# Latent attention: query rows laid out by head in three blocks, with two half-width latent-query products side by side

**Trace summary.** The page is one execution under the profiler, slowest core; times in us unless marked ns, Lnnn a source line. Parts: engine busy times, 40 slices in busy tenths (PEclk is TensorE's granted clock), DMA queues, the critical chain, the costliest instruction groups (busy, mean ns, idle before and its releaser), DMA issues. The chain is left out here.

```text
span 1430.0 us, 24926 instructions
## 1 busy us (share of the span) xinstructions
PE 1259.5 (88%) x9098; PEld 827.5 (58%) x9098; DVE 823.0 (58%) x1799; ACT 545.5 (38%) x1257; POOL 530.2 (37%) x605
## 2 busy tenths in 40 slices
PE   7999999838593587799999987599999999899998
PEld 4868769536352344467777766345555555344487
DVE  5363654548137657667676523577777774743343
ACT  4554736133122277666766431044343451000000
POOL 3453635541643267575686411232223211500000
PEclk9999999858597599999999977799999999999999
DMA  3010044723896300221312110110000205533100
GB/s 129 23 37 15 22 148 164 245 99 139 246 234 215 102 18 16 38 40 24 50 28 28 25 25 1 64 37 21 21 21 21 71 1 162 183 106 99 33 8 22
DMA packets 163367, 106.57 MB, mean 75 GB/s; under 512 B 88128, under 2 KB 153000, under 8 KB 161984
## 3 DMA queue, kind: packets, MB, share of 16 engines
q1 hardware_dynamic: 155104, 88.31, 22.0%
q0 software_dynamic: 4496, 13.33, 3.0%
q10 hardware_dynamic: 3664, 3.55, 0.8%
HBM read 84.16 MB, written 22.35 MB: 74 GB/s over the span
## 5 line engine op out<-in xcount | busy, mean ns | idle before, releaser
L2757 PE MATMUL la_banks<-la_xe,la_f_w 128*128 128x512 f32 x348 | 153.1, 598 | 3.7 <-DVE la_xe L3135 3.7
L2118 DVE SCALAR_TENSOR_TENSOR dh_front<-dh_pj,df_conv,dh_front 128x510 f32<-128x510 f32 x144 | 107.4, 746 | 76.0 <-ACT dh_front L1857 72.2
L3298 POOL TENSOR_TENSOR la_area<-la_area 128x512 f32<-128x512 f32 x48 | 60.3, 1280 | 180.8 <-DVE la_area L2978 160.4
L2757 PEld LDWEIGHTS la_banks<-la_xe,la_f_w 128*128 128x128 f32 x348 | 66.0, 192 | 84.9 <-issue 84.9
L2561 PE MATMUL la_banks<-xT,la_area 128*128 128x512 f32 x192 | 90.5, 610 | 10.7 <-DMA la_area<-latent 10.7
L343 POOL TENSOR_TENSOR wa_qkT<-wa_t_cos,wa_t_sin 128x512 f32<-128x512 f32 x40 | 50.8, 1270 | 97.2 <-DVE wa_t_sin L317 97.2
L3135 DVE TENSOR_TENSOR la_xe<-xT,la_area 128x1024 f32<-128x1024 f32 x29 | 52.8, 1835 | 56.3 <-PE la_banks L2757 49.8
L2875 ACT ACTIVATE la_area<-la_banks,la_nmax 128x256 f32<-128x256 f32 x128 | 59.0, 475 | 58.6 <-DVE la_nmax L2987 58.6
L347 POOL TENSOR_TENSOR mw_gu<-mw_gu,const 128x384 f32<-128x384 f32 x64 | 63.6, 1000 | 29.9 <-ACT mw_gu L364 29.9
L3318 POOL TENSOR_TENSOR la_o_rstd<-la_o_var,la_minus_half 128x1 f32<-128x1 f32 x8 | 6.4, 805 | 166.0 <-DVE la_o_var L3197 166.0
L2561 PEld LDWEIGHTS la_banks<-xT,la_area 128*128 128x128 f32 x192 | 35.3, 193 | 50.1 <-issue 38.5
(11 more groups left out here) (593 smaller groups left out, 3018.0 us busy)
## 6 DMA issues: line engine op xcount, KB each, us to landing
placed<-mw_rows SPq DMA_DIRECT2D x8, 768.0 KB, 9.9
mw_gu<-in_L_ffn_w_gate SPq DMA_DIRECT2D x16, 384.0 KB
mw_gu<-in_L_ffn_w_up SPq DMA_DIRECT2D x16, 384.0 KB
mw_d<-in_L_ffn_w_down SPq DMA_DIRECT2D x16, 384.0 KB, 9.6
mw_rows<-placed SPq DMA_DIRECT2D x8, 768.0 KB, 5.4
la_area<-w_table POOLq DMA_DIRECT2D x6, 1024.0 KB, 11.9
pairs<-me_picked SPq DMA_DIRECT2D x7, 704.0 KB
mw_gu<-in_L_xattn_pairs SPq DMA_DIRECT2D x4, 1024.0 KB, 20.1
```

Of the source, the lines that this page charges most:

```text
L2118: dve.scalar_tensor_tensor(dst, src[:, :, 0:SEQ - j], conv[:, a, m, D_CONV - 1 - j:D_CONV - j], dst, ALU.mult, ALU.add).then_inc(tapped, 1)
L2757: mm = pe.matmul(acc[c][m], f_w[n % SLOTS][:, m, k, :], xe[(n - U) % RING][:, k, :], start=first and k == 0, stop=last and k == KC - 1)
L3298: pool.tensor_tensor(qrot[:, c, n, :], prod[:, c, 2 * n, :], prod[:, c, 2 * n + 1, :], ALU.add).then_inc(rotated, 1)
```

**Starting point.**

- median of 3 runs: 1438.49 us (1435.69 to 1439.11)
- profiled execution: 1431.81 us, span 1430.0 us
- busy over the span: PE 88%, DVE 58%, ACT 38%, POOL 37%
- from the first query product to the last latent query: about 916 to 1155 us
- L2977, L2978, L2980 to L2982, rotation products on DVE: 0.68 to 0.69 us each, whether of 128 or of 64 partitions
- L3298, rotation sums on POOL: 1.28 us each
- L2998, softmax division on DVE, a group of four: 1.14 us at the least
- L2561, four PE instructions of 128x512 (one query block) in a row: 1.88 us
- L2616, eight PE instructions, 64 weight columns each, 256 wide, in halves of the array by turns: 1.08 us
- L2632, four PE instructions, 128 weight columns each, 256 wide: 1.03 to 1.13 us

**Computes.**

```python
B, S, L = (2, 128, 128)      # the shapes that arrive: 4 batches of 256 queries and 256 keys
DIM_Q, H, K, D_C, D_CQ, R = (256, 16, 128, 64, 192, 64)

def _rotate_half(x):
    half = x.shape[-1] // 2
    return jnp.concatenate([-x[..., half:], x[..., :half]], axis=-1)

def _apply_rope(x, sin, cos):
    return x * cos + _rotate_half(x) * sin

q_hk = (hidden_q @ Wq.T).reshape(Bv, Sv, H, K)
q_big = jnp.einsum('bshk,hkq->bshq', q_hk, w_kc_q)
q_big = _apply_rope(q_big, sin_q[None, :, None, :], cos_q[None, :, None, :])
kv_r = _apply_rope(kv_c, sin_k[None], cos_k[None])
q_r = jnp.einsum('bshq,hqr->bhsr', q_big, W_qr)
k_r = jnp.einsum('bld,hdr->bhlr', kv_r, W_kr)
scores = jnp.einsum('bhsr,bhlr->bhsl', q_r, k_r)
attn = jax.nn.softmax(scores, axis=-1)
ctx_c = jnp.einsum('bhsl,bld->bhsd', attn, kv_r)
ctx_lat = jnp.einsum('bhsd,hkd->bhsk', ctx_c, w_kc_kv)
ctx = ctx_lat.transpose(0, 2, 1, 3).reshape(Bv, Sv, H * K)
return ctx @ Wo.T
```

**Change tried.** The rows of a pair are laid out by head. Block 0 holds rows 0:96 and 160:192 of head 0, block 1 rows 96:160 of both heads, block 2 rows 64:96, 160:192 and 0:64 of head 1. Block 0 then needs only the 64 weight columns of head 0 and block 2 only those of head 1: `latent_queries` has two products with 64 columns, on separate halves of the output partitions, and one full product for block 1, in place of three full ones. The partner of a row now stands in another block or at another partition, so the sine products are cut by partner: a half takes 4, 3 and 4 DVE instructions for its three blocks, where it took 2, 2 and 3. GpSimd waits for all three blocks before the second and third sum; before, the second sum waited for two blocks. When the weights are absorbed, two 192-column products per 128 input rows take the place of three, and ACT has four copies for `mabs` in place of three. The host lays the weight columns out accordingly.

```diff
-                bank = kp[:, k, 0:384].rearrange("p (n c) -> p n c", n=3)
-                first = w_kcq[:, 0, :].rearrange("p (n c) -> p n c", n=2)
-                second = w_kcq[:, 1, :].rearrange("p (n c) -> p n c", n=2)
-                w0, w1 = w_q[:, 0, P * k:P * k + P], w_q[:, 1, P * k:P * k + P]
-                pe.matmul(bank[:, 0:2, 0:X_HALF], w0, first, start=True, stop=True)
-                pe.matmul(bank[:, 0:2, X_HALF:P], w1, second[:, :, 0:32], start=True, stop=True)
-                pe.matmul(kp[:, k, 256:384].rearrange("p (n c) -> p n c", n=2), w1, second[:, :, 32:X_HALF], start=True, stop=True)
+                for h in range(2):
+                    pe.matmul(kp[:, k, X_CQ * h:X_CQ * h + X_CQ], w_q[:, h, P * k:P * k + P], w_kcq[:, h, :], start=True, stop=True)
...
-                act.copy(m3[0:X_HALF, 0:2, 0:CTX], heads[0:X_HALF, :, 0:CTX])
-                act.copy(m3[X_HALF:P, 0:2, CTX:P], heads[X_HALF:P, :, CTX:P])
-                act.copy(m3[:, 2, CTX:P], kt[:, 0, 256 + CTX:384]).then_inc(l_copied, 1)
+                act.copy(m3[:, 0, 0:CTX], kt[:, 0, 0:CTX])
+                act.copy(m3[0:CTX, 1, 0:CTX], kt[0:CTX, 0, P:P + CTX])
+                act.copy(m3[CTX:P, 1, CTX:P], kt[CTX:P, 0, P + CTX:2 * P])
+                act.copy(m3[:, 2, CTX:P], kt[:, 0, 2 * P + CTX:3 * P]).then_inc(l_copied, 1)
...
-                    for n in range(3):
-                        mm = pe.matmul(po, mabs[i % 2][:, n, :], qrot[:, c, n, :], start=(n == 0), stop=(n == 2))
-                    mm.then_inc(qc_done, 1)
+                    pe.matmul(po[0:CTX, :], mabs[i % 2][:, 0, 0:CTX], qrot[:, c, 0, :], start=True, stop=False)
+                    pe.matmul(po[CTX:P, :], mabs[i % 2][:, 2, CTX:P], qrot[:, c, 2, :], start=True, stop=False)
+                    pe.matmul(po, mabs[i % 2][:, 1, :], qrot[:, c, 1, :], start=False, stop=True).then_inc(qc_done, 1)
...
+                PARTNERS = [((0, 64, 3, 0), (64, 32, 1, 96), (96, 32, 1, 64)), ((0, 64, 1, 0), (64, 64, 5, 64)), ((64, 64, 3, 64), (0, 32, 5, 32), (32, 32, 5, 0))]
+
                 def rope(i, c, n):
                     dve.wait_ge(qb_done, 6 * i + 3 * c + n + 1)
                     if i >= 1:
                         dve.wait_ge(rotated, 6 * (i - 1) + 3 * c + 3)
-                    if n < 2:
-                        cos, sin = (("x_cos0", "x_sin1"), ("x_cos1", "x_sin0"))[n]
-                        dve.tensor_tensor(by_two(prod[:, c, 2 * n, :]), by_two(qb[:, n, :]), table(cos), ALU.mult)
-                        ins = dve.tensor_tensor(by_two(prod[:, c, 3 - 2 * n, :]), by_two(qb[:, n, :]), table(sin), ALU.mult)
-                    else:
-                        dve.tensor_tensor(by_two(prod[:, c, 4, :]), by_two(qb[:, 2, :]), table("x_cos2"), ALU.mult)
-                        dve.tensor_tensor(by_two(prod[0:CTX, c, 5, :]), by_two(qb[CTX:P, 2, :]), table("x_sin2", CTX, P), ALU.mult)
-                        ins = dve.tensor_tensor(by_two(prod[CTX:P, c, 5, :]), by_two(qb[0:CTX, 2, :]), table("x_sin2", 0, CTX), ALU.mult)
+                    dve.tensor_tensor(by_two(prod[:, c, 2 * n, :]), by_two(qb[:, n, :]), table(f"x_cos{n}"), ALU.mult)
+                    for lo, size, slot, to in PARTNERS[n]:
+                        ins = dve.tensor_tensor(by_two(prod[to:to + size, c, slot, :]), by_two(qb[lo:lo + size, n, :]), table(f"x_sin{n}", lo, lo + size), ALU.mult)
                     ins.then_inc(rope_done, 1)
...
-                            pool.wait_ge(rope_done, 6 * i + 3 * c + max(n, 1) + 1)
+                            pool.wait_ge(rope_done, 6 * i + 3 * c + min(n + 2, 3))
                             if n == 0 and i >= 1:
                                 pool.wait_ge(qc_done, 2 * (i - 1) + c + 1)
                             pool.tensor_tensor(qrot[:, c, n, :], prod[:, c, 2 * n, :], prod[:, c, 2 * n + 1, :], ALU.add).then_inc(rotated, 1)
```

More of the change, by code:

```diff
@@ L46, with pair_table_angles @@
 F_E, F_H = 16, 128
+def pair_table_angles(dim):
+    f = np.float32
+    iv = (f(1.0) / np.power(f(10000.0), (np.arange(0, dim, 2, dtype=f) / f(dim)))).astype(f)
+    return np.repeat((np.arange(SEQ, dtype=f)[:, None] * iv[None, :]).astype(f), 2, axis=1).T
 def constants():
@@ L73, in constants @@
     parts["lower16"] = np.repeat(row % 32 >= 16, 1, 1)
[L75 to L85, removed]
+    j = np.arange(X_CQ)
+    angle, partner = pair_table_angles(X_CQ), (j + X_HALF) % X_CQ
+    turn = np.where(j[:, None] < X_HALF, np.sin(angle[partner]), -np.sin(angle[partner]))
+    for n, rows in enumerate((np.r_[0:X_HALF, 160:X_CQ], np.r_[X_HALF:160, X_HALF:160], np.r_[64:X_HALF, 160:X_CQ, 0:64])):
+        parts[f"x_cos{n}"], parts[f"x_sin{n}"] = np.cos(angle[rows]), turn[rows]
+    small = pair_table_angles(CTX)
     parts["k_cos"] = np.concatenate([np.cos(small)] * 2, 0)
@@ L574, in _ @@
                 act.copy(wabs.rearrange("p (k n) -> p k n", k=KC), kp[:, :, 0:384])
-                heads, m3 = kt[:, 0, 0:256].rearrange("p (n c) -> p n c", n=2), mabs.rearrange("p (n c) -> p n c", n=3)
-                act.copy(m3[0:X_HALF, 0:2, 0:CTX], heads[0:X_HALF, :, 0:CTX])
-                act.copy(m3[X_HALF:P, 0:2, CTX:P], heads[X_HALF:P, :, CTX:P])
-                act.copy(m3[:, 2, CTX:P], kt[:, 0, 256 + CTX:384]).then_inc(l_copied, 1)
+                m3 = mabs.rearrange("p (n c) -> p n c", n=3)
+                act.copy(m3[:, 0, 0:CTX], kt[:, 0, 0:CTX])
+                act.copy(m3[0:CTX, 1, 0:CTX], kt[0:CTX, 0, P:P + CTX])
+                act.copy(m3[CTX:P, 1, CTX:P], kt[CTX:P, 0, P + CTX:2 * P])
+                act.copy(m3[:, 2, CTX:P], kt[:, 0, 2 * P + CTX:3 * P]).then_inc(l_copied, 1)
                 act.wait_ge(mo_done, 1)
@@ L854, in absorb @@
                     for k in range(KC):
[L855 to L860, removed]
+                        for h in range(2):
+                            mm = pe.matmul(tp[:, k, X_CQ * h:X_CQ * h + X_CQ], w_q[:, h, P * k:P * k + P], w_kcq[:, h, :], start=True, stop=True)
                     mm.then_inc(wabs_done, 1)
@@ L988, in _ @@
                 for n in range(OTHERS):
-                    m3, heads2 = pw[n % 2][:, 768:1152].rearrange("p (n c) -> p n c", n=3), ht[:, 0, 0:256].rearrange("p (n c) -> p n c", n=2)
+                    m3 = pw[n % 2][:, 768:1152].rearrange("p (n c) -> p n c", n=3)
                     act.wait_ge(wabs_done, n + 1)
@@ L994, in _ @@
                     act.wait_ge(mabs_done, n + 1)
-                    act.copy(m3[0:X_HALF, 0:2, 0:CTX], heads2[0:X_HALF, :, 0:CTX])
-                    act.copy(m3[X_HALF:P, 0:2, CTX:P], heads2[X_HALF:P, :, CTX:P])
-                    act.copy(m3[:, 2, CTX:P], ht[:, 0, 256 + CTX:384])
+                    act.copy(m3[:, 0, 0:CTX], ht[:, 0, 0:CTX])
+                    act.copy(m3[0:CTX, 1, 0:CTX], ht[0:CTX, 0, P:P + CTX])
+                    act.copy(m3[CTX:P, 1, CTX:P], ht[CTX:P, 0, P + CTX:2 * P])
+                    act.copy(m3[:, 2, CTX:P], ht[:, 0, 2 * P + CTX:3 * P])
                     act.copy(pw[n % 2][:, 1152:1408], ht[:, 1, 0:DIM]).then_inc(pw_kept, 1)
@@ L3341, in build, with by_head @@
         latent_and_mixture(nc, env, a, latent, pairs, w_table, out)
[L3344 to L3348, removed]
+def by_head(w):
+    first = np.r_[0:X_HALF, 160:X_CQ, X_HALF:160]
+    second = np.r_[X_HALF:160, 64:X_HALF, 160:X_CQ, 0:64]
+    return np.stack([w[0::2][:, :, first], w[1::2][:, :, second]], 1).reshape(w.shape)
 def pair_rows(Wq, w_kc_q, W_qr, W_kr, w_kc_kv, Wo):
@@ L3354, in pair_rows @@
     low = lambda w: np.concatenate([w, np.zeros((X_H // 2, P - X_R, w.shape[2]), w.dtype)], 1)
-    return np.concatenate([heads(Wq.reshape(X_H, X_K, DIM)), heads(w_kc_q), low(pair_columns(W_qr.transpose(0, 2, 1))),
+    return np.concatenate([heads(Wq.reshape(X_H, X_K, DIM)), heads(by_head(w_kc_q)), low(heads(by_head(W_qr.transpose(0, 2, 1)))),
                            low(heads(W_kr.transpose(0, 2, 1))), heads(w_kc_kv), heads(Wo.T.reshape(X_H, X_K, DIM))], 2)
```

**After the run.** Run time went up by 3.6%.

| | before | after |
|---|---|---|
| median of 10 runs each | 1435.21 us | 1486.01 us |
| ratio (95% interval) | | 1.0355 (1.0337 to 1.0373) |
| profiled execution, its span | 1431.81 us, 1430.0 us | 1489.17 us, 1487.1 us |
| first query product | 915.71 us | 923.14 us |
| from there to the end of the span | 514.3 us | 564.0 us |

The kernel became 50.8 us slower, 3.55%. Ahead of the first query product the two versions differ only in how the weights are absorbed. So profiles are compared from that product on, and there the difference is 49.7 us.

A forecast was written before the change was run, and what follows sets the result against it. The prediction took TensorE as the bound before and the order of VectorE's and GpSimd's work as the bound after. 28 us over seven periods, about 4.5 us for the first pair, less 0.9 us: about +32 us, 1470 us, range 1459 to 1479.

The forecast's parts named there:

- a chain of VectorE and GpSimd: From the row maxima through the rotation products to GpSimd's sum: their order, not busy time, would push a pair beyond 32.2 us.
- the chain at 4.0 us more a pair: Steady pair, between second groups of latent queries: 4.8 - 0.4 + 1.3 - 0.9 - 0.8, about 4.0 us; 28 us over seven periods.
- seven of the eight added products: VectorE's stretch from row maxima to last rotation product: seven new products cost 4.8 us, about 0.4 us filling a wait.
- the shorter group of latent queries: TensorE's latent queries: the shorter group brings VectorE's row maxima 0.9 us forward in each pair.
- The later sum: GpSimd's second rotation sum now comes behind VectorE's last rotation product, adding 1.3 us a pair.
- the slack: Between the end of GpSimd's add and the second latent queries: 0.8 us, subtracted from the added time a pair.
- The shift between the two softmax divisions: VectorE's softmax divisions: the first grows from 1.46 towards 2.58 us, the second falls from 2.58 towards 1.5 us: nothing net.
- a third off a group of latent queries: TensorE's latent queries: each group loses about 0.86 of 2.74 us, twice a pair, so 1.7 us.
- The 4.5 us for the first pair: First pair, already bound by VectorE: eight products and a sum put its second latent queries back by about 4.5 us.
- the 0.46 us: First pair before the change: its last sum follows the products by 0.46 us, taken as showing VectorE the bound.
- strongest way to the other side: VectorE's idle time, 7.7 us a pair, absorbs its new work; TensorE stays bound, 14 us faster, 1425 us; faster: chance 0.04.
- The tail: The end of the kernel, after the periods: it gives 0.9 us back.

**Why the prediction was wrong.**

The forecast was 1470 us, within 1459 to 1479, slower by about 32 us. Measured were 1486.0 us, slower by 50.8. The direction and the mechanism of the slower chain were right; the size was not, because one term was left out and the first period was priced like the later ones.

**The main cause.** The new layout cuts the sine products into more pieces, 22 rotation products a pair in place of 14, and each piece costs VectorE 0.69 us whether it covers 128, 64 or 32 partitions. Six of the eight added ones stand in VectorE's stretch from a pair's row maxima to its last product, behind which GpSimd's sums and TensorE's latent queries wait; that stretch grew from 16.0 to 20.1 us. With the products back to 14 (on wrong rotation partners) and all the rest of the change kept, the kernel took 1435.7 us, 1.0013 of before (0.9998 to 1.0028): the loss is gone. With the products cut alone, in the kernel before, it took 1479.2 us.

**What held.** The forecast said that TensorE was the bound before: it was busy for all 32.20 us of a steady pair. It said that the order would make a chain of VectorE and GpSimd the bound, though either engine's busy time fitted below 32.2 us. That held too: VectorE has 30.0 us of work in a pair of 37.8 us, and TensorE waits 3.0 us for the last sum.

**A sum that came out right with wrong terms.** The forecast put the chain at 4.0 us more a pair. With TensorE's wait filled by products whose result is thrown away, the clock stayed at 1.00 and a pair took 36.2 us, 4.0 us more than before. Its terms were off, though, and cancelled. It laid seven of the eight added products behind the row maxima and priced them at 4.8 us less 0.4; the rows show six, and 4.1 us. It let the shorter group of latent queries bring the maxima 0.9 us forward; it was 0.6 us. The later sum was put at 1.3 us and added 1.2, the slack at 0.8 us and was that: 4.1 - 0.6 + 1.2 - 0.8 is about 4.0 again. The shift between the two softmax divisions, taken as nothing net, was nearly that: the first went from 1.46 to 2.45 us, the second from 2.58 to 1.44 us.

**The step that failed: the clock.** The forecast priced TensorE's work at its speed of before and put nothing for what follows an idle stretch, though a chain 4.0 us longer than TensorE's old work implies one. TensorE stood idle for 3.0 us in each steady pair, and the latent queries after it ran at the lower clock: 3.5 us for a group that took 2.06 us elsewhere in the same pair, at a granted clock of 0.58. Filling the wait gave back 1.6 us a pair and 9 to 11 us of the kernel, and 1475.5 us would have been within the range. Ahead of the second pair's second group the wait was 4.6 us and the lower clock lasted for about 6 us.

**The second miss: the first period.** A period runs from the second group of latent queries of one pair to that of the next. The forecast took 4.0 us for all seven. The first grew by 8.2 us (26.8 to 35.0), and by 6.6 us (to 33.4) with the waits filled. The kernel before shows the reason in two rows:

```profile
936.16 1.22 DVE L2987 TENSOR_REDUCE la_nmax<-la_banks 128x4 f32<-128x1024 f32 x1 [5.65 <-PE la_banks L2592]
...
959.03 2.84 PE L2576 MATMUL la_banks<-la_area 128*128 128x512 f32 x6 [0.76 <-POOL la_area L3298]
```

In this period VectorE's chain starts at the maxima of 936.16 us, ahead of all the pair's products, so all eight added ones lie on it: from there to the last product it took 21.5 us before and 27.5 after. And there was no slack to use up, since TensorE already waited 0.76 us for the sum.

**Smaller misses.** The half-width pair was to take a third off a group of latent queries, 0.86 us. It took off 0.6 us (2.67 to 2.06 us): the halves run side by side, but the pair takes 1.01 us from its first start to that of the full product, where two full instructions take 0.86, and the full product behind it takes 1.05 us. And what is saved there pays for the later second sum and no more: without the added products the rest of the change was worth nothing (1.0013 of before), and the later sum alone cost 0.57 us a pair. The 4.5 us for the first pair were not added up from rows, and the 0.46 us that the forecast took for the time from the last product to its sum is GpSimd's idle time ahead of the sum. The forecast's strongest way to the other side was that VectorE's idle time would take up the new work and leave a gain of 14 us. It failed twice: the work was not taken up, and without it there was no gain.

**Where the 18 us are.** The count is from the starts of the second groups of latent queries in the two profiles. The five later periods are 27.8 us longer together, about 5.6 each, where 20.0 were forecast: 7.8 us over. The first and second period are 8.2 and 7.4 us longer (26.8 to 35.0, 32.3 to 39.8), 7.7 us over the two forecasts of 4.0. The first pair was put at 4.5 us and came to 5.5. The tail was to give 0.9 us back and took 0.7; its first group, too, runs at the lower clock, but the tail also differs by 1.1 us between two profiles in which it holds the same work, so this term is rough. That is 7.8 + 7.7 + 1.0 + 1.6 = 18.1 us, and with the forecast's own 28 + 4.5 - 0.9 = 31.6 us it makes the 49.7 us between the profiles. Of the 7.7 us, filling the waits took away 1.6 and 3.0 us (periods of 33.4 and 36.8 us), which are the clock's; 2.6 us are the chain of the first period, as told above, and 0.4 us of the second period stay open.

**What to carry to other kernels.**

Price a rearrangement in instructions, not in rows: a product over 32 partitions cost VectorE as much as one over 128, so a layout that saves matrix columns and cuts the elementwise work in pieces pays twice. Where a tuned loop has one engine busy throughout, look for the second chain just below it: here it had 0.8 us of slack in 32 us, and six of the eight added instructions lay on it. Look at the first round of such a loop by itself: here all eight lay on it, with no slack. And when a forecast has TensorE waiting for some microseconds, add what may follow at the lower clock: here 1.6 us behind a wait of 3.0 us.

**What the runs showed of the hardware.**

- A wait of TensorE of 2.1 to 3.0 us, once in a pair of about 37 us, mostly brought the lower clock, but not each time. With the products cut in the kernel before, four of five waits of 2.11 us did (0.68 after one of them) and one left the clock at 1.00. Every wait of 3.0 us and more between 925 and 1215 us did, in all the profiles (0.58 after one of 3.00 us). A wait of 2.63 us in the first period left it at 1.00 in the changed kernel and brought 0.57 with the second groups' waits filled. A wait of 0.61 us, in the change without the added products, left it at 1.00, and so did one of 1.65 us with the later sum alone. After 4.63 us it was 0.50 for longer, as the windows view of TensorE alone in the changed kernel shows (stretch, length, busy us, granted clock, DMA share, GB/s); the wait ended at 980.19 us.

```profile
980.19:983.50 3.31, 3.31 (x6) 0.50 0.00 0
983.50:985.00 1.50, 1.50 (x7) 0.50 0.00 0
985.00:987.00 2.00, 2.00 (x11) 0.64 0.84 270
```

- Two products of 64 weight columns on separate halves start within 0.03 us of each other at either clock, but at the full clock the pair took 1.01 us where two full instructions take 0.86. The Trainium skill (TensorEngine Tiling (Array Packing), Key Properties) says that tiles work independently and that a change of tiling mode drains the engine. The trace agrees with the first; the excess would fit the second, but no run here isolates it.
- Four softmax divisions (128x256 each, both operands in SBUF) took 1.14 us alone and, in the changed kernel, 1.44 us beside one of GpSimd's sums and 2.45 to 3.04 us beside two, while the row maxima, which read PSUM, took 1.23 us both alone and under two sums (1110.65 and 1130.78 us). The Trainium skill (SBUF — State Buffer, Who interferes with whom) says that VectorE and GpSimd share a pair of ports, which `tensor_scalar` can need and `tensor_reduce` on this chip does not; both rows agree.
